# Moving two kinds of load in one engine's queue: the last pair's w_1 and its row of biases, in a two-layer attention and mixture-of-experts kernel

## The chip, the cores and the metric

The kernel runs on one core of a Trainium2 chip. The metric is the device time of one execution in microseconds (us). Five engines run side by side and meet at semaphores: PE (TensorE, matrix multiplies, with PEld its weight loads), DVE (VectorE), ACT (ScalarE), POOL (GpSimd) and SP (SyncE). In this kernel SP computes nothing: it waits for semaphores and issues every DMA, one after the other, in the order in which the program writes them.

## The reference, cut to what matters

`x` is 8 x 512 x 256. A cross-attention layer comes first (stage A of the kernel, and not touched). Then each of the 8 batch elements goes through the 2 best of 4 experts, each a whole encoder layer:

```
def _encoder_layer(x, iw, ib, ow, ob, l1w, l1b, l2w, l2b, n1w, n1b, n2w, n2b):
    qkv = x @ iw.T + ib                      # 16 heads of 16
    attn = softmax(q k^T / 4);  o = attn v
    o = o @ ow.T + ob
    x = layernorm(x + o, n1w, n1b)
    ff = relu(x @ l1w.T + l1b) @ l2w.T + l2b
    return layernorm(x + ff, n2w, n2b)
gate_logits = x.mean(axis=1) @ gate_w.T + gate_b      # top 2 of 4, softmax weights
out = x + sum over the two experts of weight * _encoder_layer(layernorm(x))
```

## The kernel before

Stage B runs over 16 pairs (batch element, expert). It is a software pipeline: iteration i does the attention of pair i in 32 steps, and between these steps the second half of pair i-1: the output projection, the first layernorm, the hidden layer (`w_1`, relu), the second matrix (`w_2`), the second layernorm, and the sum into `acc`. Matrix operands are kept as a high and a low part, and a product is the sum of three partial products. After iteration 15 there is no pair left to overlap with, and the second half of pair 15 runs by itself: the **tail**.

What comes between attention and projection: ACT copies the unnormalized outputs and the softmax sums of a group of four heads out of PSUM (`take_o`, L1178, into `o_raw`). SP then issues two DMAs for each group, `gather_o` (outputs to `o_flat`, L828) and `turn_sums` (sums to `z_turned`, L834). When two groups are there, DVE takes reciprocals (`invert_sums`, L1429), SP sends them to DRAM (`inverses_out`, L840, to `z_scratch`) and loads them back, spread over the partitions (`inverses_back`, L847, to `rz_b`). DVE multiplies (`divide`, L1435), ACT makes the high part (`o_high_part`, L1182), POOL the low part (`o_low_part`, L1252), and PE projects (`project`, L1053): for each tile of 128 rows first four products that need the high part alone, then two that need the low part.

`rows` holds the six rows of biases and layernorm weights of one expert (`load_rows`, L804, 768 KB since it is repeated over 128 partitions). Its first user in a pair is POOL's `add_out_bias` (L1271), which stands in POOL's program ahead of the second `o_low_part` of the pair:

```
            o_low_part(PAIRS - 1, 0)
            add_out_bias(PAIRS - 1)
            o_low_part(PAIRS - 1, 1)
```

`load_rows` waits for `acc_ready`, which DVE's `second_end` of the pair before raises (L1421), as the rows of that pair are read until then. `w_1` is loaded in two halves of 1 MB into `w_a` and `w_b` (`load_w_1`, L778, with the small `b_hid`, L801). It waits in the tail for `taken(PAIRS - 1, HID + 7)`: ACT has taken the last hidden chunk of pair 14 (L1204), so PE reads neither buffer any more. `w_2` (L807) follows in four loads. All of these go through SP's one queue, written by hand; there is no scheduler.

Of the kernel before, what the change touches and what calls it, by code (L numbers as in the profile page):

```python
# [26 lines left out]
T = S // P  # L27
# [7 lines left out]
PAIRS = B * TOPK  # L35
# [603 lines left out]
QK, V, PROJ, TURN_Y, HID, FF = 0, 4, 8, 12, 14, 22  # L639
# [27 lines left out]
def bank_of(n):  # L667
    return BANKS[n]


def slot_count(i, n):

    def up_to(last, ahead, behind):
        slots = [m for m, _ in ORDER if (ahead and m < PROJ) or (behind and m >= PROJ)]
        if last is not None:
            slots = slots[:slots.index(last) + 1]
        return len([m for m in slots if bank_of(m) == bank_of(n)])

    ahead, behind = up_to(None, True, False), up_to(None, False, True)
    if isinstance(i, int) and i <= 0:  # L680
        return (i + 1) * ahead + up_to(n, True, False)
    if isinstance(i, int) and i >= PAIRS - 1:
        return 2 * ahead + (PAIRS - 2) * (ahead + behind) + (i - PAIRS + 1) * behind + up_to(n, False, True)
    return (i - 1) * (ahead + behind) + (2 * ahead + up_to(n, True, True))


def stage_b(nc, dram, x2_dram, x2T_dram, w_dram, z_dram, out, keep):

    with ExitStack() as ctx:
# [6 lines left out]
        def sem(name):  # L696
            return ctx.enter_context(nc.semaphore("b_" + name))
# [56 lines left out]
        acc_ready, stored = sem("acc_ready"), sem("stored")  # L754
# [13 lines left out]
        def _(sp):  # L768
            def expert_of(i):
                return sp.value_load(index[:, bass.ds(i, 1)], min_val=0, max_val=E - 1)  # L770

            def whole(src, e):
                return src[bass.ds(e, 1)]
# [3 lines left out]
            def load_pieces(dst, e, first, n, landed):  # L777
                sp.dma_start(dst, whole(pieces, e)[:, first:first + n].rearrange(  # L778
                    "o k p h n -> p (o h) k n")).then_inc(landed, DMA)
# [5 lines left out]
            def load_v(e):  # L785
                sp.dma_start(w_b[:, :, :, 0:D].bitcast(F32), whole(pieces, e)[:, 2].rearrange(
                    "o p h (c n) -> p (o h) c n", c=C)).then_inc(v_w_in, DMA)
                sp.dma_start(b_v[:], whole(dram["b_v"], e).to_broadcast([P, D])).then_inc(v_w_in, DMA)
# [9 lines left out]
            def load_w_1(e, half):  # L798
                load_pieces((w_b if half else w_a)[:].bitcast(F32), e, 4 + 2 * half, 2, w_1_in[half])
                if half == 0:  # L800
                    sp.dma_start(b_hid[:], whole(dram["b_hid"], e).rearrange("o p n -> p (o n)")).then_inc(w_1_in[0], DMA)  # L801

            def load_rows(e):
                sp.dma_start(rows[:], whole(dram["rows"], e).to_broadcast([P, 6, D])).then_inc(rows_in, DMA)  # L804
# [8 lines left out]
            def load_sums(n):  # L813
                sp.dma_start(acc[:], out[bass.ds(n // TOPK, 1)].rearrange("o (t p) d -> p (o t) d", p=P)).then_inc(acc_in, DMA)

            def fill_stacks(g):
                rows_of = slice(32 * g, 32 * g + 32)
                for r in range(2):
                    for block_no, places in enumerate((((Q_HIGH, 1, 0), (K_HIGH, 1, 1)), ((Q_HIGH, 2, 0),), ((Q_LOW, 2, 0),))):
                        row = 64 * r + HD * block_no  # L820
                        for place, n, at in places:
                            sp.dma_start(stack[row:row + HD, 2 * g:2 * g + 2, at:at + n, :].bitcast(F32),
                                         qk_parts[rows_of, r, place:place + n, :].bitcast(F32)).then_inc(stack_in[g], DMA)

            def gather_o(n, g):
                sp.wait_ge(o_sb, n * GROUPS + (g + 1))
                row = 64 * (g % 2)
                sp.dma_start(o_flat[row:row + 64, g // 2, :], o_raw[0:P:2, g % 2, :]).then_inc(o_moved[g % 2], DMA)  # L828
                turn_sums(n, g)

            def turn_sums(n, g):
                if n * C + g // 2 - 1 > 0:
                    sp.wait_ge(z_inverted, n * C + g // 2 - 1)
                sp.dma_start(z_turned[32 * g:32 * g + 32, :], o_raw[1:P:VW, g % 2, :]).then_inc(z_moved[g % 2], DMA)  # L834

            def inverses_out(n, c):
                if n * C + c - 1 > 0:
                    sp.wait_ge(rz_in, (n * C + c - 1) * DMA)
                sp.wait_ge(z_inverted, n * C + (c + 1))
                sp.dma_start(z_dram[c].rearrange("h (a n) -> (h a) n", n=H * S // P),  # L840
                             rz_turned[64 * c:64 * c + 64, :]).then_inc(rz_moved, DMA)
# [12 lines left out]
            def store_sums(n):  # L854
                sp.dma_start(out[bass.ds(n // TOPK, 1)].rearrange("o (t p) d -> p (o t) d", p=P), acc[:]).then_inc(stored, DMA)

            def taken(i, n):
                sp.wait_ge(slot_taken[bank_of(n)], slot_count(i, n))
# [15 lines left out]
            def iteration(i, before, left):  # L874
                even = before % 2 == 0
                e_here = expert_of(i)
                if before:
                    e_last = expert_of(i - 1)
                if left > 2:
                    e_ahead = expert_of(i + 2)  # L880
                if before:
                    sp.wait_ge(st_mm, i * STEPS)
                    fill_stacks(3)
                    if before >= 2:
                        sp.wait_ge(acc_ready, (i - 1) * T)
                    if before >= 3 and not even:
                        store_sums(i - 2)
                    load_rows(e_last)
                    load_w_2(e_last, 0)
                    gather_o(i - 1, 3)  # L890
                    load_w_2(e_last, 1)
                    inverses_out(i - 1, 1)
                    inverses_back(i - 1, 1)
                shift_rows(i, 1)
                if before:
                    load_w_2(e_last, 2)
                if left > 1:
                    taken(i, QK + 3)
                if before:
                    load_w_1(e_last, 0)  # L900
                elif left > 2:
                    load_qk(e_ahead)
                if left > 1:
                    sp.wait_ge(qk_low, i * 4 + 8)
                    fill_stacks(0)
                gather_o(i, 0)
                if before:
                    load_w_2(e_last, 3)
                shift_rows(i, 2)
                if left > 1:  # L910
                    taken(i, V + 3)
                if before:
                    load_w_1(e_last, 1)
                elif left > 2:
                    load_v(e_ahead)
                if left > 1:
                    sp.wait_ge(st_mm, i * STEPS + 16)
                    fill_stacks(1)
                if before and not even:
                    if before >= 3:  # L920
                        sp.wait_ge(stored, (i - 1) // TOPK * DMA)
                    load_sums(i - 1)
                if left > 2 and even:
                    load_x2T(i + 2)
                if before:
                    taken(i, PROJ + 3)
                load_w_out(e_here)
                load_x2(i)
                gather_o(i, 1)
                inverses_out(i, 0)  # L930
                inverses_back(i, 0)
                shift_rows(i, 3)
                if before and left > 2:
                    taken(i, HID + 5)
                    load_qk(e_ahead)
                if left > 1:
                    sp.wait_ge(st_mm, i * STEPS + 24)
                    fill_stacks(2)
                if before and left > 2:
                    taken(i, HID + 7)  # L940
                    load_v(e_ahead)
                gather_o(i, 2)
                if left > 1:
                    shift_rows(i + 1, 0)

            in_order(iteration)(sp)
            e_last = expert_of(PAIRS - 1)
            gather_o(PAIRS - 1, 3)
            inverses_out(PAIRS - 1, 1)
            inverses_back(PAIRS - 1, 1)  # L950
            taken(PAIRS - 1, HID + 7)
            load_w_1(e_last, 0)
            load_w_1(e_last, 1)
            sp.wait_ge(acc_ready, (PAIRS - 1) * T)
            load_rows(e_last)
            for k in range(4):
                load_w_2(e_last, k)
            for t in range(T):
# [591 lines left out]
```

## Time and profile before

| | us |
|---|---|
| median of 3 runs (1964.9 to 1973.67) | 1969.43 |
| the profiled execution | 1965.04 |
| its span, first to last instruction | 1963.3 |
| busy: PE / DVE / ACT / POOL | 1688.8 / 1314.2 / 997.8 / 627.3 |

The span is what the trace covers; 1.7 us of the execution lie around it. Times in the trace count from the span's start. The busy times are sums over the whole span, of which the tail is the last 70 us.

### The profile page before, as it was taken

The numbers are of one execution on the slowest core, as the hardware profiler recorded it, in microseconds if no ns is written. First come the engines' busy times: TensorE is split into PE (matmuls) and PEld (weight loads), VectorE is DVE, ScalarE is ACT, GpSimd is POOL, SyncE is SP. The second block draws the span as 40 slices with busy tenths as digits, with TensorE's granted clock in tenths as the row PEclk, the third lists the DMA queues.
The fourth block names the chain that finished last, engine by engine and source line by source line (L and its number), as shares of the span: only waits on it lengthen the run. The fifth ranks groups of instructions, "written<-read, shape, count | busy, mean of one in ns | idle before, by whom it ended". The sixth has DMA issues, their size and how long they took to land.

```text
span 1963.3 us, 29371 instructions
## 1 busy us (share of the span) xinstructions
PE 1688.8 (86%) x10060; PEld 1004.3 (51%) x10060; DVE 1314.2 (67%) x2253; ACT 997.8 (51%) x1540; POOL 627.3 (32%) x594
## 2 busy tenths in 40 slices
PE   6888888824879999999899999989899999999856
PEld 1455555522325564646555464646555564645436
DVE  0577777733657778686776868676777768676624
ACT  3343444310546565656566565655556565655532
POOL 0244445411113332333333233332433332332224
PEclk9999999966879999999999999999999999999888
DMA  3244454526445666575555656565655655573420
GB/s 79 73 165 174 158 185 165 191 99 123 98 108 140 165 144 156 132 187 143 147 151 146 161 133 155 130 173 128 162 140 130 166 142 151 135 174 78 135 104 25
DMA packets 150676, 272.58 MB, mean 139 GB/s; under 512 B 26898, under 2 KB 65938, under 8 KB 148370
## 3 DMA queue, kind: packets, MB, share of 16 engines
q1 hardware_dynamic: 150546, 270.91, 51.3%
q8 instruction: 74, 1.21, 0.3%
q14 instruction: 56, 0.46, 0.1%
HBM read 164.41 MB, written 46.66 MB: 108 GB/s over the span
## 4 chain that ended last, share of the span: by engine, by line
PE 44%; DVE 12%; DMA 8%; issue 5%; ACT 3%; SPq 3%; POOL 3%; ACTq 0%; POOLq 0%; DVEq 0%
PE b_shared L1078 10%; PE b_shared L1094 9%; PE b_o L1040 7%; PE b_st L1025 7%; DVE neg_max L1373 6%; PE b_max L1005 6%; DMA z_turned<-o_raw 4%; DMA stack<-shift 2%; PE b_shared L1053 1%; DMA z_scratch<-rz_turned 1%; POOL qk_parts L1247 1%; PE b_shared L982 1%; DVE r L1380 1%; DVE stats_b L1376 1%; PE b_shared L1063 1%
## 5 line engine op out<-in xcount | busy, mean ns | idle before, releaser
L1373 DVE TENSOR_REDUCE neg_max<-b_max 128x2 f32<-128x1024 f32 x512 | 626.6, 1224 | 308.6 <-PE b_max L1005 303.7
L1217 ACT ACTIVATE prob_b<-b_st 128x1024 f32<-128x1024 f32 x512 | 525.4, 1026 | 462.0 <-PE b_st L1025 460.4
L1005 PE MATMUL b_max<-stack 48*128 48x512 f32 x1024 | 237.2, 459 | 67.3 <-DVE neg_max L1373 55.3
L1040 PE MATMUL b_o<-prob_b,v_aug 128*32 128x512 f32 x2048 | 278.5, 616 | 0.1
L1025 PE MATMUL b_st<-stack 49*128 49x512 f32 x1024 | 260.0, 503 | 17.4 <-ACT prob_b L1217 8.4
L1266 POOL TENSOR_TENSOR rstd_b<-var_eps_b,minus_half_b 128x1 f32<-128x1 f32 x128 | 91.4, 714 | 551.1 <-DVE var_eps_b L1379 551.1
L1259 POOL TENSOR_TENSOR hid_parts<-hid_full,hid_parts 128x512 fp32r<-128x512 f32 x128 | 168.4, 1316 | 179.5 <-ACT hid_full L1204 179.3
L1025 PEld LDWEIGHTS b_st<-stack 49*128 49x128 f32 x1024 | 97.8, 186 | 232.3 <-ACT prob_b L1217 108.2
L1094 PE MATMUL b_shared<-w,hid_parts 128*128 128x256 f32 x1536 | 202.2, 288 | 1.0 <-POOL hid_parts L1259 0.8
L1094 PEld LDWEIGHTS b_shared<-w,hid_parts 128*128 128x128 f32 x1536 | 190.7, 195 | 15.8 <-issue 14.4
L1005 PEld LDWEIGHTS b_max<-stack 48*128 48x128 f32 x1024 | 100.2, 191 | 132.7 <-DVE neg_max L1373 105.3
L1247 POOL TENSOR_TENSOR qk_parts<-qk,qk_parts 128x512 fp32r<-128x512 f32 x64 | 86.4, 1352 | 234.4 <-ACT qk_parts L1163 234.4
L1078 PE MATMUL b_shared<-act_parts,w_b 128*128 128x256 f32 x768 | 109.6, 294 | 24.5 <-ACT hid_full L1204 24.5
L238 PE MATMUL a_scores<-G,xnT 128*128 (+1 forms) x256 | 122.8, 603 | 7.2 <-ACT VW L365 6.8
L982 PE MATMUL b_shared<-x2T_b,w_a 128*128 128x512 f32 x384 | 111.1, 428 | 18.2 <-DMA x2T_b<-x2T_scratch 18.2
L1197 ACT ACTIVATE hid_parts<-b_shared,b_hid 128x256 fp32r<-128x256 f32 x256 | 108.3, 482 | 34.4 <-PE b_shared L1078 34.4
L416 POOL TENSOR_TENSOR attn<-attn,rz 128x384 f32<-128x384 f32 x32 | 46.9, 1467 | 237.9 <-DVE rz L481 237.9
L258 PE MATMUL a_bank<-VW,attnT 128*128 128x256 f32 x512 | 117.6, 383 | 1.1 <-ACT attnT L323 1.1
L1078 PEld LDWEIGHTS b_shared<-act_parts,w_b 128*128 128x128 f32 x768 | 99.6, 198 | 35.2 <-ACT hid_full L1204 31.6
L1204 ACT ACTIVATE hid_full<-b_shared,b_hid 128x256 f32<-128x256 f32 x256 | 109.4, 494 | 0.0
L1053 PE MATMUL b_shared<-w_out,act_parts 128*128 128x256 f32 x384 | 71.2, 319 | 44.2 <-DVE r L1393 21.5
L1078 PE MATMUL b_shared<-act_parts,w_a 128*128 128x256 f32 x768 | 108.5, 293 | 0.0
(122 smaller groups left out, 2108.1 us busy)
## 6 DMA issues: line engine op xcount, KB each, us to landing
w_a<-w_scratch SPq DMA_DIRECT2D x32, 1024.0 KB, 5.6
stack<-qk_parts SPq DMA_DIRECT2D x256, 128.0 KB, 4.8
w<-w_scratch SPq DMA_DIRECT2D x64, 512.0 KB, 5.4
w_scratch<-w_parts SPq DMA_DIRECT2D x48, 512.0 KB, 3.0
stack<-qk_parts SPq DMA_DIRECT2D x256, 64.0 KB, 4.2
w_b<-w_scratch SPq DMA_DIRECT2D x16, 1024.0 KB, 6.4
w_full<-in_w_all SPq DMA_DIRECT2D x48, 256.0 KB, 3.8
rows<-in_rows SPq DMA_DIRECT2D x16, 768.0 KB, 5.4
```

The source lines that it names most:

```text
L238: last = pe.matmul(score_banks[t % 2][:, half * 512:(half + 1) * 512], xnT[:, t % 2, c, :], G[:, c, half * 8:half * 8 + 8, bass.ds(b, 1), ...
L258: last = pe.matmul(out_bank[:, 0:D], attnT[:, m, :], VW[:, m, :], start=(m == 0), stop=(m == M - 1))
L982: last = pe.matmul(bank[:], w_a[:, a, c, u * P:(u + 1) * P], x2T[:, b, c, :], start=(c == 0 and (a, b) == (0, 0)), stop=(c == C - 1 and (a ...
L1005: last = pe.matmul(max_banks[:, k, :], q_stack[stack_rows(h, 0), h // 2, qc * P:(qc + 1) * P], k_stack[stack_rows(h, 0), h // 2, :], start ...
L1025: last = pe.matmul(st_banks[:, k, :], k_stack[stack_rows(h, 1), h // 2, kc * P:(kc + 1) * P], q_stack[stack_rows(h, 1), h // 2, :], start= ...
L1040: last = pe.matmul(o_bank[32 * j:32 * j + 32, :], v_aug[:, odd, kc, first:first + VW], prob[:, (s - 1 + j // 2) % RING, j % 2, :], start=( ...
L1078: last = pe.matmul(bank[:, m % 2 * D:(m % 2 + 1) * D], w_1[:, a, c, m % 4 * P:(m % 4 + 1) * P], act_parts[:, b, c, half * D:(half + 1) * D ...
L1094: last = pe.matmul(bank[:, 0:D], hid_parts[:, a, m, t * P:(t + 1) * P], w_2[:, b, m, :], start=(m == 0 and (a, b) == (0, 0)), stop=(m == M ...
L1204: last = act.activation(hid_full[:, n % 2, k * D:(k + 1) * D], bank[:, k * D:(k + 1) * D], ACT.Relu, bias=b_hid[:, m:m + 1])
L1217: act.activation(prob[:, s % RING, :, :].rearrange("p n q -> p (n q)"), st_banks[:].rearrange("p n q -> p (n q)"), ACT.Exp).then_inc(prob_ ...
L1259: pool.tensor_tensor(hid_parts[:, 1, 2 * q:2 * q + 2, half * D:(half + 1) * D], hid_full[:, n % 2, :].rearrange("p (m n) -> p m n", m=2), ...
L1373: dve.tensor_reduce(neg_max[:, g, qc, half:HG:2], max_banks[:], X, ALU.max, negate=True).then_inc(max_done, 1)
```

## The change

Only code for SP is edited, in two places. The loads of `w_1` for pair 15 move from the tail into iteration 15 (`left == 1`), ahead of the gather of group 2, with the wait that they had. In the tail, the wait for `acc_ready` and `load_rows` move ahead of `inverses_out` and `inverses_back`. The number of instructions and of DMAs stays the same.

```
                 if before and left > 2:
                     taken(i, HID + 7)
                     load_v(e_ahead)
+                if left == 1:
+                    taken(i, HID + 7)
+                    load_w_1(e_here, 0)
+                    load_w_1(e_here, 1)
                 gather_o(i, 2)
                 if left > 1:
                     shift_rows(i + 1, 0)
@@
             e_last = expert_of(PAIRS - 1)
             gather_o(PAIRS - 1, 3)
+            sp.wait_ge(acc_ready, (PAIRS - 1) * T)
+            load_rows(e_last)
             inverses_out(PAIRS - 1, 1)
             inverses_back(PAIRS - 1, 1)
-            taken(PAIRS - 1, HID + 7)
-            load_w_1(e_last, 0)
-            load_w_1(e_last, 1)
-            sp.wait_ge(acc_ready, (PAIRS - 1) * T)
-            load_rows(e_last)
             for k in range(4):
                 load_w_2(e_last, k)
```

SP's order at the end of iteration 15, before (each row is a line of the kernel, what is issued, and the semaphores it waits for; ISA rows compute addresses):

```order
L851 DMA stack<-shift 2x2x512 [waits b_shift_sb]
L828 DMA o_flat<-o_raw 64x512 [waits b_o_sb]
L834 DMA z_turned<-o_raw 32x1x64 [waits b_z_inverted]
L770 TENSOR_LOAD index
L770 ISA x2
```

The same place now:

```order
L851 DMA stack<-shift 2x2x512 [waits b_shift_sb]
L778 ISA [waits b_slot_taken1]
L778 DMA w_a<-w_scratch 128x4x512
L801 ISA
L801 DMA b_hid<-in_b_hid 128x8
L778 ISA
L778 DMA w_b<-w_scratch 128x4x512
L828 DMA o_flat<-o_raw 64x512 [waits b_o_sb]
L834 DMA z_turned<-o_raw 32x1x64 [waits b_z_inverted]
L770 TENSOR_LOAD index
```

The wait for the hidden chunk and three loads now stand ahead of group 2's gather and sums.

SP's order in the tail, before, from the gather of group 3 on:

```order
L828 DMA o_flat<-o_raw 64x512 [waits b_o_sb]
L834 DMA z_turned<-o_raw 32x1x64 [waits b_z_inverted]
L840 DMA z_scratch<-rz_turned 64x64 [waits b_z_inverted,b_rz_in]
L847 DMA rz_b<-z_scratch 128x1x512 [waits b_rz_moved,b_o_ready]
L778 ISA [waits b_slot_taken1]
L778 DMA w_a<-w_scratch 128x4x512
L801 ISA
L801 DMA b_hid<-in_b_hid 128x8
L778 ISA
L778 DMA w_b<-w_scratch 128x4x512
L804 ISA [waits b_acc_ready]
L804 DMA rows<-in_rows 128x1536
```

The same place now:

```order
L828 DMA o_flat<-o_raw 64x512 [waits b_o_sb]
L834 DMA z_turned<-o_raw 32x1x64 [waits b_z_inverted]
L804 ISA [waits b_acc_ready]
L804 DMA rows<-in_rows 128x1536
L840 DMA z_scratch<-rz_turned 64x64 [waits b_z_inverted,b_rz_in]
L847 DMA rz_b<-z_scratch 128x1x512 [waits b_rz_moved,b_o_ready]
L807 ISA
L807 DMA w<-w_scratch 128x2x512
```

The rows stood behind the inverses' way out and back and the three loads for `w_1`; now they stand ahead of the inverses, with nothing but the last gather and sums before them, and `w_2` follows the inverses directly.

## Rows read from the trace of the kernel before

**Rows 1.** The page: the span.
```profile
span 1963.3 us, 29371 instructions
```

**Rows 2.** The chain that ended last, tail: start us, us, what.
```profile
1894.59 2.16 DMA z_turned<-o_raw
...
1897.44 1.71 DMA z_scratch<-rz_turned
...
1902.47 10.24 DMA rows<-in_rows
...
1912.84 2.34 POOL x_b L1271
1915.18 1.23 POOL act_parts L1252
...
1916.45 0.81 PE b_shared L1053 x2
...
1960.69 0.48 DVE acc L1421
```

**Rows 3.** Timeline, all engines, 1878 to 1906: start us, us, instruction, [idle before <-releaser].
```profile
1879.18 0.90 ACT L1204 ACTIVATE hid_full<-b_shared,b_hid 128x256 f32<-128x256 f32 x2
...
1893.55 0.48 DVE L1421 SCALAR_TENSOR_TENSOR acc<-r,weight,acc 128x256 f32<-128x256 f32 x1
1893.89 0.62 ACT L1182 CAST act_parts<-o_flat 128x512 fp32r<-128x512 f32 x1
...
1894.58 1.26 POOL L1252 TENSOR_TENSOR act_parts<-o_flat,act_parts 128x512 fp32r<-128x512 f32 x1 [1.66 <-ACT act_parts L1182]
1894.59 0.61 SPq L834 DMA_DIRECT2D z_turned<-o_raw  x1
...
1901.62 0.66 SPq L778 DMA_DIRECT2D w_b<-w_scratch  x1
...
1903.17 0.69 DVE L1435 TENSOR_TENSOR o_flat<-o_flat,rz_b 128x512 f32<-128x512 f32 x1 [5.80 <-DMA rz_b<-z_scratch]
1903.89 0.62 ACT L1182 CAST act_parts<-o_flat 128x512 fp32r<-128x512 f32 x1 [9.39 <-DVE o_flat L1435]
...
1904.61 1.19 PE L1053 MATMUL b_shared<-w_out,act_parts 128*128 128x256 f32 x4 [11.28 <-issue]
```

**Rows 4.** The tile rows, whole span: its 16 loads, issue to landing.
```profile
DMA to landing us min/median/max: 4.4/5.4/10.2
```

**Rows 5.** Timeline of SP, 1714 to 1730, an earlier iteration: issue, us, what.
```profile
1715.71 5.20 SPq L822 DMA_DIRECT2D stack<-qk_parts  x8
1721.40 0.36 SPq L804 DMA_DIRECT2D rows<-in_rows  x1
...
1725.04 0.62 SPq L807 DMA_DIRECT2D w<-w_scratch  x1
1729.16 0.50 SPq L840 DMA_DIRECT2D z_scratch<-rz_turned  x1
```

**Rows 6.** DMA issues, 1725 to 1730: count, KB, us from issue to landing.
```profile
w<-w_scratch SPq DMA_DIRECT2D x1, 512.0 KB, 6.0
z_scratch<-rz_turned SPq DMA_DIRECT2D x1, 16.0 KB, 2.1
```

**Rows 7.** DMA issues, 1900 to 1902: the two halves of w_1 in the tail.
```profile
w_a<-w_scratch SPq DMA_DIRECT2D x1, 1024.0 KB, 5.4
w_b<-w_scratch SPq DMA_DIRECT2D x1, 1024.0 KB, 9.2
```

**Rows 8.** Stretches of PE: us, busy (x), granted clock, DMA share, GB/s.
```profile
1884.00:1892.00 8.00, 7.87 (x61) 1.00 0.00 0
1931.49:1957.10 25.61, 21.68 (x176) 1.00 0.03 11
```

**Rows 9.** Timeline of PE, 1926 to 1946: the same 24 matmuls at two clocks.
```profile
1926.97 5.02 PE L1078 MATMUL b_shared<-act_parts,w_a 128*128 128x256 f32 x24
...
1942.07 2.99 PE L1078 MATMUL b_shared<-act_parts,w_a 128*128 128x256 f32 x24
```

More of the change, by code:

```diff
@@ L941, in iteration @@
                     load_v(e_ahead)
+                if left == 1:
+                    taken(i, HID + 7)
+                    load_w_1(e_here, 0)
+                    load_w_1(e_here, 1)
                 gather_o(i, 2)
@@ L948, in _ @@
             gather_o(PAIRS - 1, 3)
+            sp.wait_ge(acc_ready, (PAIRS - 1) * T)
+            load_rows(e_last)
             inverses_out(PAIRS - 1, 1)
             inverses_back(PAIRS - 1, 1)
[L951 to L955, printed above, removed]
             for k in range(4):
```

## The prediction, made before the changed kernel was run

> **What bounds the kernel now.** I started from the page, which gives the span [rows 1], and went straight to the chain of waits, since the edits lie in the last 85 us. In the tail nothing overlaps, so whatever stands on the chain there is paid in full. The chain [rows 2] is to be read from left to right: the last sums reach `z_turned`, their reciprocals go out to `z_scratch`, then the chain leaves the inverses and follows SP's queue to one load, `rows`, which takes 10.24 us to land. Only then POOL adds the bias (2.34 us), makes the low part of o (1.23 us), and PE starts the last two of the first six projection matmuls at 1916.45. From there to the last DVE instruction at 1960.69 the chain holds compute and no load.
>
> The timeline of all engines [rows 3] shows what else was ready. The inverses were back at 1903.17, when DVE divides; ACT had made the high part by 1904.51, and PE did the four matmuls that need it at 1904.61 to 1905.80. Then PE waited for POOL, and POOL for the rows. Two paths therefore meet at 1916.45: the rows' path, which was last, and the inverses' path, which had been ready long before. What the change is worth is the distance between them, plus or minus what the change does to the second.
>
> Why the rows were late: they were issued at 1902.47, behind two 1 MB loads [rows 2, 7], and landed after 10.24 us where the median of the sixteen is 5.4 and the fastest 4.4 [rows 4].
>
> **What the new end of the wait is.** I put the inverses' path together as if the rows were there in time. DVE starts at 1903.17 and ACT at 1903.89. For the group before, POOL began its low part 0.69 us after ACT began the high part (1894.58 against 1893.89), so here it can begin at 1904.58 [rows 3]. From POOL's start to PE's last two matmuls it was 1.27 us (1916.45 less 1915.18) [rows 2]; so PE would start them at 1905.85, and its four earlier matmuls are done at 1905.80 and do not hold this up. The distance to 1916.45 is 10.60 us. That is the whole gain if the inverses are not touched.
>
> **The rows' new time.** SP has issued the last `z_turned` by 1895.20 [rows 3]. It then waits for `acc_ready`, which DVE's sum at 1893.55 has raised by 1894.03, so the wait is over when SP comes to it. Between the end of the `w_b` issue (1902.28) and the rows' issue (1902.47) there were 0.19 us [rows 2, 3], so the rows go out at 1895.39. With the fastest landing, 4.4 us, they are there at 1899.8, with the median at 1900.8. POOL's addition ends 2.34 us and some 0.1 us of waiting later, at 1902.2 to 1903.2, ahead of 1904.58. The addition and the load are hidden, and stay so until the load takes over 6.7 us (1904.58 less 2.44 less 1895.39 = 6.75).
>
> **What the rows cost the inverses.** This is the unknown: the same queue now carries 768 KB ahead of the 16 KB of inverses. The issue itself costs nothing, as SP is waiting for the reciprocals until 1897.44 anyway. The transfer may cost. The trace has one case close to it: a `w_2` load issued at 1725.04 and landed after 6.0 us, at 1731.0, and the inverses issued at 1729.16 landed after 2.1 us, at 1731.3 [rows 5, 6]; alone they needed 1.71 us [rows 2]. So the small transfer came in right behind the large one, about 0.2 to 0.3 us later. If it does so here, it lands at about 1900.0 with the fastest rows and 1901.0 with the median, where it landed at 1899.15 before: 0.85 or 1.85 us lost. If the rows are through by then, nothing is lost. Those loads of rows were issued behind eight stack loads [rows 5], while here the queue holds only a gather and the sums, which land at 1896.75 [rows 2]. Hence I lean to the near end and take 0.3 us.
>
> The Trainium skill (DMA: Bandwidth & Descriptors, section Queues, rings and completion order) says that on each DMA engine the descriptors of one queue are consumed in order, and that the increment which reports a transfer lands only after every earlier write of that engine. By this the inverses cannot be reported ahead of the rows; the rows at 1731.0 and 1731.3 agree [rows 5, 6]. By that rule the gain would be 9.75 us with the fastest rows and 8.75 with the median; without it, 10.6.
>
> **What moving w_1 costs and frees.** ACT frees the buffers with the instructions that end at 1880.08 [rows 3]; SP then issues three loads. One of them took 0.66 us to issue, with 0.19 us to the next [rows 2, 3], so three are about 2.6 us as an estimate, and group 2's gather goes out at about 1882.7. Behind it in SP's queue stand only group 2's sums and the tail. Nobody needs group 2's gather and sums before the reciprocal of groups 2 and 3, which waits for group 3's sums at 1896.75 [rows 2]. The two halves took 5.4 and 9.2 us while rows and `w_2` were sharing the engines [rows 7]; by these they land by about 1891.5 even so, over 5 us before. The DMA engines were idle there, 0.00 in 1884 to 1892 [rows 8]. So this costs nothing; without that cover each further us of the w_1 loads would be a us on the chain. It gives nothing by itself either: no matmul waits for `w_1` in the tail now. The `w_2` loads follow the inverses as the other loads did, and the first use of either weight moves with the chain.
>
> **The clock.** After the restart PE runs at the lower of its two levels: the same 24 matmuls take 5.02 us at 1926.97 and 2.99 us at 1942.07 [rows 9]. From 1931.49 on the granted clock is 1.00 [rows 8], 2.4 GHz. PE's idle time in front of it falls from two stretches to about one, but work after the restart is the same in order and spacing, so the return should come as long after the restart as before. I put this at 0, with 1 us to either side for where it happens to fall.
>
> **Sum.** 10.6 - 0.3 = 10.3 us. The profiled execution took 1965.04 us, so it would take 1954.7. The median of the three runs lies 4.4 us higher, at 1969.43, and the tail is in both, so I predict 1959.1 us for the median, 0.52% less. About half a per cent, 9.8 us, is what a measurement of this kernel can tell from no change, as the three runs span 1964.9 to 1973.67.
>
> **Rivals.**
> - *The rows hold back the inverses.* For it is the pair at 1731.0 and 1731.3; against it, that here the queue ahead is nearly empty. The loss is 0.85 to 1.85 us by the rows' usual landing, and 6.6 us if they took the 10.2 us of the slowest [rows 4] (landing 1905.6, inverses about 0.2 later against 1899.15). Gains of 9.75, 8.75 and 4.0 us: 1959.7, 1960.7, 1965.4. Chance 0.33, nearly all of it within half a per cent. The rule of the Trainium skill named above (DMA: Bandwidth & Descriptors, Queues, rings and completion order) is the mechanism of this rival; the pair at 1731.0 and 1731.3 agrees with it.
> - *The change does not do what it says*, because something else than the rows holds PE until 1916: for instance POOL's low part waits for a thing that the profile puts down to the rows. Against it: DVE, ACT and PE's first four matmuls were through by 1905.8, and the addition began 0.13 us after the rows landed. 1969.4, chance 0.03.
> - *Slower: the w_1 loads stand ahead of the last sums.* If 2 MB issued from 1880.1 on were still in the queue when the sums go out at 1894.6, the reciprocal waits for them. It decides from 1907.1 on, 10.3 us after 1896.8: w_1 would need 27 us to land. At 40 us, to 1920, the kernel would be 13 us slower, 1982. The idle engines and 9.2 us for the slower half [rows 7, 8] are against it. Chance 0.03.
> - *The clock comes back late.* From the place where it rose, PE has 21.68 us of work left [rows 8]; at half clock each us of it costs 0.68 more (5.02 / 2.99 - 1), at most 14.7 us. If it never rose, the kernel would end 14.7 - 10.3 = 4.4 us slower, 1973.8; coming back 3 us late costs up to 2 us, 1961.1. Nothing in the trace asks for it. Chance 0.03.
>
> **How the numbers follow.** The forecast, a gain of 10.3 us (own range 9.8 to 10.6, 1958.8 to 1959.6), has the remaining 0.58. It and the first rival lie within 2 us of one another; what sets the range is the spread of medians, -4.5 to +4.2 us in the three runs, and the slowest rows. 1954.5 to 1965.5 takes in both; I give 1954 to 1966. Since the forecast sits just above the half per cent, small things decide its side: of its 0.58 I count 0.48 as faster, and 0.07 of the first rival by the run-to-run spread, so 0.55 faster; same are the rest of both (0.10 and 0.26), the third and the clock (0.03 each), 0.42; slower is the w_1 rival, 0.03.
>
> **What the profile after would show.** The rows issued at about 1895.4 and landed by 1900.8; the addition of POOL done before DVE's division; the inverses landing between 1899.15 and 1901; PE's two matmuls at about 1906.1; the chain in the tail running through `rz_b` and no longer through `rows`; no wait for `w_1`, or of the reciprocal for group 2. A PE start later than 1908, or a matmul of the hidden layer waiting for a load, would make the prediction wrong.

## The result

| | us |
|---|---|
| predicted, with its range | 1959.1 (1954 to 1966) |
| changed kernel, median of 12 runs | 1953.87 (1942.53 to 1959.69) |
| kernel before, median of 12 runs beside it | 1963.82 (1954.67 to 1974.81) |
| ratio to before, 95% interval | 0.9935 (0.9911 to 0.9958) |
| profiled execution and its span | 1942.53 and 1940.8 |

Faster by 0.65%, with an interval of 0.42 to 0.89%; 0.52% had been forecast. The measured median lies 0.13 us below the range. The twelve runs of the kernel before include the three on which the prediction was based. One run of the kernel before, beside the experiments, took 3005.65 us and is counted in no ratio and no mean below.

The profile after shows the chain in the tail as it was forecast. The page's span and the chain of waits (start us, us, what; the lines of the computing engines have numbers one higher than before):

```profile
span 1940.8 us, 29371 instructions
```

```profile
1880.61 0.59 ACT o_raw L1179
...
1881.81 2.20 DMA z_turned<-o_raw
...
1884.71 1.86 DMA z_scratch<-rz_turned
...
1886.64 3.85 DMA rz_b<-z_scratch
...
1890.61 0.70 DVE o_flat L1436
...
1892.03 1.29 POOL act_parts L1253
...
1893.36 0.81 PE b_shared L1054 x2
...
1938.15 0.48 DVE acc L1422
```

Beside [rows 2], `rows` has left the chain and the inverses' way back, `rz_b`, has taken its place. A timeline of all engines shows when the rows were asked for and when POOL could use them:

```profile
1882.66 0.34 SPq L804 DMA_DIRECT2D rows<-in_rows  x1
...
1886.54 2.34 POOL L1272 TENSOR_TENSOR x_b<-x_b,rows 128x1024 f32<-128x1024 f32 x1 [3.49 <-DMA rows<-in_rows]
```

POOL is done with the bias at 1888.88 (1886.54 + 2.34), 1.7 us before DVE gets the inverses at 1890.61. The DMA issues of 1882.6 to 1885.5 (count, KB, us to landing), to be held against [rows 4]:

```profile
rows<-in_rows SPq DMA_DIRECT2D x1, 768.0 KB, 3.7
z_scratch<-rz_turned SPq DMA_DIRECT2D x1, 16.0 KB, 1.9
```

The rows landed after 3.7 us, faster than any of the sixteen before. The inverses needed 1.86 us where they had needed 1.71 us, so 0.15 us of the 0.3 allowed for.

Absolute times of the two profiles can't be compared: the last copy of o out of PSUM starts at 1880.61 here and at 1893.40 in the profile before, though up to it the engines that compute have the same instructions in the same order. In the chain of waits before:

```profile
1893.40 0.59 ACT o_raw L1178
```

The **distance** from that copy to PE's last two matmuls of the first projection tile can: 1893.36 - 1880.61 = 12.75 us against 1916.45 - 1893.40 = 23.05 us, 10.3 us less. From the copy to the end of the span it is 60.2 us against 69.9, 9.7 us less. The remaining 12.8 us of the 22.5 us between the two spans lie ahead of the edit: from ACT's last hidden chunk of pair 14, for which the first moved load waits, to the copy it is 14.22 us in both profiles (1866.39 to 1880.61, and 1879.18 to 1893.40).

### The profile page after: what moved, and what is told of

Read it like the earlier page. It is cut to its first block, busy times and chain, and to the rows that moved or that the text cites. A ratio compares the mean times of both kernels' runs of the same rounds, so it can differ in the third digit from the quotient of the medians.

```text
span 1940.8 us, 29371 instructions
## 1 busy us (share of the span) xinstructions
PE 1679.9 (87%) x10060; PEld 996.4 (51%) x10060; DVE 1314.6 (68%) x2253; ACT 998.0 (51%) x1540; POOL 627.7 (32%) x594
## 4 chain that ended last, share of the span: by engine, by line
PE 45%; DVE 12%; DMA 8%; issue 5%; ACT 4%; POOL 2%; SPq 2%; ACTq 0%; POOLq 0%; DVEq 0%
PE b_shared L1079 10%; PE b_shared L1095 10%; PE b_o L1041 7%; PE b_st L1026 7%; DVE neg_max L1374 6%; PE b_max L1006 6%; DMA z_turned<-o_raw 4%; DMA stack<-shift 2%; PE b_shared L1054 1%; DMA z_scratch<-rz_turned 1%; PE b_shared L983 1%; DVE r L1381 1%; POOL qk_parts L1248 1%; DVE stats_b L1377 1%; PE b_shared L1064 1%
## 5 line engine op out<-in xcount | busy, mean ns | idle before, releaser
L416 POOL TENSOR_TENSOR attn<-attn,rz 128x384 f32<-128x384 f32 x32 | 46.9, 1467 | 237.9 <-DVE rz L481 237.9
L258 PEld LDWEIGHTS a_bank<-VW,attnT 128*128 128x128 f32 x512 | 96.0, 192 | 14.0 <-ACT attnT L323 1.7
```

The source lines that it names most:

```text
L258: last = pe.matmul(out_bank[:, 0:D], attnT[:, m, :], VW[:, m, :], start=(m == 0), stop=(m == M - 1))
```

## The experiments

Three questions: which of the two moves gives the gain, whether a load ahead of the inverses really holds them back, and where the part of the measured time that the tail does not explain comes from. A last experiment shortens what the change left on the chain. The distance is the one just named; ratios are to the kernel before, run beside each.

**The w_1 loads alone.** In the changed kernel the rows go back behind the inverses:

```
             gather_o(PAIRS - 1, 3)
-            sp.wait_ge(acc_ready, (PAIRS - 1) * T)
-            load_rows(e_last)
             inverses_out(PAIRS - 1, 1)
             inverses_back(PAIRS - 1, 1)
+            sp.wait_ge(acc_ready, (PAIRS - 1) * T)
+            load_rows(e_last)
```

> Only the w_1 loads move; the rows stay behind the inverses' way back. I measure from ACT's last copy of o (the copy into o_raw in the tail) to PE's last two matmuls of the first projection tile: 23.05 us before, 12.75 us with the whole change. Theory (the rows' own landing sets it): the rows go out right behind the inverses' load, 0.2 us after that issue, and land some 5.4 us later as w_a did from that place; with 2.44 us of POOL's addition and 1.27 us of its low part the distance is about 15.4 us, a gain of 7.7 us, ratio about 0.996. Rival (what counts is only that the rows stand ahead of the inverses): 23 us, no change, ratio 1.000.

Ratio 0.9957 (0.9924 to 0.9991), distance 15.67 us. Its chain of waits:

```profile
1886.96 0.59 ACT o_raw L1179
...
1892.85 0.63 SPq L847
...
1893.68 5.20 DMA rows<-in_rows
...
1899.02 2.34 POOL x_b L1272
1901.35 1.23 POOL act_parts L1253
...
1902.63 0.81 PE b_shared L1054 x2
```

The rows are on the chain again, but go out 0.2 us behind the inverses' load instead of behind 2 MB more, and land in 5.20 us instead of 10.24. So taking w_1 out of the way is by itself worth 23.05 - 15.67 = 7.4 us of distance in these profiles (63.0 us from the copy to the end); the rival, that only the place ahead of the inverses counts, falls.

**The rows alone.** In the kernel before only the rows move; w_1 stays in the tail, behind the inverses:

```
             gather_o(PAIRS - 1, 3)
+            sp.wait_ge(acc_ready, (PAIRS - 1) * T)
+            load_rows(e_last)
             inverses_out(PAIRS - 1, 1)
             inverses_back(PAIRS - 1, 1)
             taken(PAIRS - 1, HID + 7)
             load_w_1(e_last, 0)
             load_w_1(e_last, 1)
-            sp.wait_ge(acc_ready, (PAIRS - 1) * T)
-            load_rows(e_last)
```

> Only the rows move ahead of the inverses; w_1 stays in the tail behind them. Theory (w_1 is needed by no one until long after, and moving it neither costs nor gives): distance 12.75 us as with the whole change, no matmul of the hidden layer waits for w_a or w_b, ratio about 0.995 (a gain of 10.3 us). Rival (the early w_1 is part of the gain): the first hidden matmul waits for a load, the distance is the same but the tail after it is 2 us or more longer than with the whole change.

Ratio 0.9945 (0.9919 to 0.9972), distance 12.98 us, and the hidden layer waits for no load. The chain of waits:

```profile
1889.84 0.59 ACT o_raw L1178
...
1893.90 2.30 DMA z_scratch<-rz_turned
...
1896.27 3.67 DMA rz_b<-z_scratch
...
1902.82 0.81 PE b_shared L1053 x2
```

From the copy to the end it is 59.9 us. This is the whole gain with half the change. Either move takes the rows out from behind w_1; moving the rows does it fully, and once that is done moving w_1 adds nothing.

**More ahead of the inverses.** The changed kernel with w_2 ahead of them as well:

```
             load_rows(e_last)
+            for k in range(4):
+                load_w_2(e_last, k)
             inverses_out(PAIRS - 1, 1)
             inverses_back(PAIRS - 1, 1)
-            for k in range(4):
-                load_w_2(e_last, k)
```

> The whole change, and the four w_2 loads (2 MB) also ahead of the inverses: the load that stands ahead of them in the queue goes from 768 KB to 2.75 MB. Theory of queue order (a small transfer is reported right behind what was issued before it): the inverses land when w_2 has, about 5.6 us later than with the whole change, distance about 18.3 us, gain over before about 4.7 us, ratio about 0.9975. Rival (small transfers pass, so the rows would not have cost anything at any size): only the issues of w_2 delay them, 1.5 us, distance about 14.2 us, gain 8.8 us, ratio about 0.9955.

Ratio 0.9998 (0.9971 to 1.0025), distance 19.72 us: the gain is gone but for 3.3 us of the distance, and no difference in time can be measured. Chain of waits and DMA issues:

```profile
1895.07 0.59 ACT o_raw L1179
...
1899.95 0.54 SPq L807
...
1900.60 7.57 DMA z_scratch<-rz_turned
...
1908.23 3.69 DMA rz_b<-z_scratch
...
1914.79 0.81 PE b_shared L1054 x2
```

```profile
rows<-in_rows SPq DMA_DIRECT2D x1, 768.0 KB, 4.1
z_scratch<-rz_turned SPq DMA_DIRECT2D x1, 16.0 KB, 7.6
```

The 16 KB of inverses, 1.71 us by themselves, take 7.57 us with 2.75 MB issued ahead of them. The prediction had this order as its first rival, and it holds here: the last load of `w_2`, issued at 1899.95, lands after 8.0 us, at about 1907.95, and the inverses at 1908.17, right behind it. That agrees with the rule of the Trainium skill (DMA: Bandwidth & Descriptors, section Queues, rings and completion order), by which the increment that reports a transfer lands after every earlier write of the engine. It cost more than the 5.6 us that I had expected, 7.0 us against the changed kernel's distance: 5.7 us in the queue (7.57 - 1.86) and 1.4 us because SP is still issuing `w_2` when the reciprocals are ready, less 0.2 us on the way back. In the changed kernel the same order is at work. In its profile the inverses go out at 1884.71, some 1.7 us before the rows land, and land at 1886.57, when POOL has just begun with the rows (1886.54). In its two later profiles and in that of the rows alone they land within 0.04 us of POOL's start as well. The way out then takes 1.83 to 2.14 us in the changed kernel and 2.30 us with the rows alone, 0.1 to 0.6 us more than by itself.

**The kernel before again, and the changed kernel again**, both unedited, to see what differs from one execution to the next.

> The kernel before, unchanged, with a profile of its own. Theory (the time ahead of the tail differs from one execution to the next, with the number of stretches at the lower clock, and the three runs of before were drawn high): ratio 1.000 within its interval, median near 1965, not near 1969; the tail of its profile again has the distance 23.05 us from ACT's last copy of o to PE's last two matmuls of the first projection tile, while the start of that copy differs from 1893.4 by several us, up to 13. Rival (the code ahead of the tail runs the same each time, and the change made it faster in some way): the copy starts at 1893 again within 2 us.

> The changed kernel, unchanged, with a profile of its own. Theory: ratio about 0.995 (the tail's 9.7 us), distance 12.75 us again within 0.3 us; the copy starts anywhere between 1880 and 1896. Rival (the change gains upstream as well): the copy starts at 1881 again and the ratio is 0.9935 or lower.

The kernel before, against itself: 1.0007 (0.9981 to 1.0034), median 1967.77, and not near 1965 as expected; the 23 runs beside it have a median of 1964.57. So medians of twelve runs of one kernel lie up to 4 us apart (1963.82 and 1967.77). Its distance was 22.24 us (the rows landed in 9.40 us this time). The changed kernel: 0.9946 (0.9919 to 0.9973), median 1953.68, distance 13.32 us, 0.3 us outside what was expected. From the chains of waits, the kernel before and then the changed one:

```profile
1903.28 0.59 ACT o_raw L1178
...
1912.38 9.40 DMA rows<-in_rows
...
1925.52 0.81 PE b_shared L1053 x2
```

```profile
1889.42 0.59 ACT o_raw L1179
...
1893.50 2.14 DMA z_scratch<-rz_turned
1895.70 4.16 DMA rz_b<-z_scratch
...
1902.74 0.81 PE b_shared L1054 x2
```

Against the first profile of the kernel before, the inverses lost 0.43 us on the way out and 0.3 us on the way back (4.28 us from the issue to DVE's start, and 3.96). The copy of o starts at 1893.40 and 1903.28 in two executions of the very same kernel, and at 1880.61 and 1889.42 in two of the other. In the other experiments above it starts at 1886.96, 1889.84 and 1895.07. So 12.8 us lie within what executions of one kernel differ by there, and they lie ahead of the first instruction that the change moves. The rival of a gain upstream falls by the runs: the means of all runs are 10.7 us apart, with 2.4 us to either side, and the tails of all profiles of the two kernels 9.6 us, which leaves about 1 us for everything ahead of the tail, no more than the error.

What differs there is seen in the clock. Each run lists its mean granted clock: of the changed kernel's first twelve, the fastest (1942.53) had 0.955 and the slowest (1959.69) 0.947, and over the twelve time and clock go together with a correlation of -0.93 (in the other sets -0.67 to -0.97). One place where they part are the same twelve matmuls at the same place of the program, after the same idle time; from the timelines of PE, the kernel before and then the changed one:

```profile
1415.43 2.42 PE L1078 MATMUL b_shared<-act_parts,w_b 128*128 128x256 f32 x12 [1.48 <-ACT hid_full L1204]
```

```profile
1414.42 1.68 PE L1079 MATMUL b_shared<-act_parts,w_b 128*128 128x256 f32 x12 [1.47 <-ACT hid_full L1205]
```

The granted clock of the stretches around them (us, PE busy, granted clock, DMA share, GB/s), in the same order:

```profile
1416.00:1420.00 4.00, 4.00 (x24) 0.57 0.36 96
```

```profile
1414.00:1418.00 4.00, 3.58 (x28) 1.00 0.65 207
```

In the first it went to its lower level (1.2 GHz) after the pause, in the second it stayed at the upper one (2.4 GHz), and the matmuls took 0.74 us less. It is not the kernel that decides this: in the second profiles the same twelve took 1.68 us in the kernel before and 2.88 us in the changed one. Added up over stretches of 4 us, up to ACT's last hidden chunk of pair 14, the clock was at its lower level for about 167 us in the first profile of the kernel before and for about 143 us in that of the changed one. At 0.40 us lost in each of them (1 - 2.99 / 5.02 [rows 9]) the 24 us are, as an estimate, 9.6 of the 12.8 us. What makes the clock fall in one execution and not in another stays open.

**A shorter way for the sums.** What is left on the chain is the way of the inverses, 1881.81 to 1890.61. In `o_raw` each sum stands 16 times already, in the odd partitions, so for the last two groups of the last pair they can be loaded straight to where they are used:

```
+            def spread_sums(n, g):
+                row = 64 * (g % 2)
+                sp.wait_ge(o_ready, n * C + 1)
+                sp.dma_start(rz[row:row + 64, :], o_raw[1:P:2, g % 2, :]).then_inc(rz_in, DMA)
...
+            def divide_by_sums(n):
...
+                for at in (slice(0, 2 * P), slice(2 * P, S)):
+                    step(dve.reciprocal(rz[:, at], rz[:, at]))
+                    dve.tensor_tensor(o_flat[:, 1, at], o_flat[:, 1, at], rz[:, at], ALU.mult).then_inc(o_ready, 1)
```

ACT's and POOL's parts go by the same halves, and the bias row that POOL adds is loaded by itself in iteration 15.

> The whole change, and for the last two groups of the last pair the sums no longer go through z_turned, z_scratch and rz_b: they are loaded from o_raw straight into rz (each stands there 16 times already), DVE takes 128 x 512 reciprocals in two halves and multiplies, ACT and POOL follow by halves, and the out-projection's bias row is loaded by itself in iteration 15, so that POOL's addition is done early. If the inverses' way is all that is left on the chain, the distance is about 7.5 us (the reciprocal of 256 columns is an estimate of 2.0 us from 0.55 us for 64 columns), 5.2 us less than with the whole change, a gain of 15 us over before, ratio about 0.992. Rival (another wait comes at once, for the rest of the rows or for the first half of the tiles): distance 10 us or more, ratio about 0.994.

Ratio 0.9928 (0.9904 to 0.9953), median 1951.96, distance 7.82 us. From the timeline of all engines:

```profile
1885.62 0.59 ACT L1192 COPY o_raw<-b_o 128x512 f32<-128x512 f32 x1 [1.19 <-PE b_o L1051]
...
1889.70 1.75 DVE L1460 RECIPROCAL rz_b<-rz_b 128x256 f32<-128x256 f32 x1 [3.45 <-DMA rz_b<-o_raw]
1891.49 0.42 DVE L1461 TENSOR_TENSOR o_flat<-o_flat,rz_b 128x256 f32<-128x256 f32 x1
...
1892.45 1.62 PE L1067 MATMUL b_shared<-w_out,act_parts 128*128 128x256 f32 x6 [6.89 <-issue]
```

The last two of the six matmuls start at 1893.44. The distance is 4.9 us shorter, where 5.2 had been expected. No other wait came in its place: the six matmuls of the fourth tile start 16.8 us after the copy, and 21.8 us after it in the changed kernel. Whether the kernel is faster than the changed one the ratios don't tell, so both ran once more, side by side.

> The kernel with the sums loaded straight to where they are needed, a second time, next to the changed kernel on the same chip. Its distance from ACT's last copy of o to PE's last two matmuls of the first projection tile was 7.8 us against 12.75 and 13.3. Theory (those 5 us are on the chain): ratio to the kernel before about 0.992, 0.0025 below that of the changed kernel. Rival (the tail after PE's restart gives half of it back through the clock, 48.9 us in its first profile against 46.9 to 49.2 elsewhere): no difference that can be measured between the two.

> The changed kernel a third time, beside the one above on the same chip: ratio about 0.9945, distance 12.7 to 13.4 us.

The shorter way: 0.9952 (0.9927 to 0.9976), median 1955.71, distance 7.80 us. The changed kernel: 0.9952 (0.9922 to 0.9983), median 1953.31, distance 13.01 us. The ratios show no difference, as the rival had it. Over all runs the shorter way has a mean of 1951.8 us (23 runs) and the changed kernel 1954.5 us (33), 2.7 us apart with some 3 us to either side by two standard errors. The profiles can tell more, as the spread ahead of the tail drops out of them: from the copy to the end of the span it is 56.7 and 57.2 us with the shorter way, against 60.2, 62.5 and 60.6 in the changed kernel. So 4 us in the mean of these five profiles reach the end of the span; in the run times this is not shown.

## Why the prediction was wrong

**The step that failed is the base.** The prediction made the sum against the profiled execution, 1965.04 - 10.3 = 1954.7, and then added 4.4 us because the median of the three runs stood at 1969.43, and laid the range about that with the spread of the same three. Those three were drawn high. The kernel before had a median of 1963.82 in the twelve runs of the result (1962.25 in the nine that were new), and over the 99 that the comparisons count (those beside each set of kernels, and its repeat) its mean is 1965.2, with single runs from 1953.2 to 1979.7. By that mean the term of 4.4 us measured 0.2 us, and by the median of the twelve -1.2 us. The profiled execution stood in the middle, and 1954.7 is 0.8 us from the measured 1953.87. That it stood there was luck: the second profile of the same kernel took 1976.42. The 4.4 us put the forecast too high and the lower end of the range 0.13 us above the result; the changed kernel's later medians, 1953.68 and 1953.31, lie below it too. A range for the median of a new sample has to hold the base's own uncertainty, and three runs that spread over 9 us leave it at several us.

**The gain.** 10.3 us were forecast. The tail of the profiles gives 10.3 us by the distances of the first pair of profiles and 8.9 by those of the second (22.24 - 13.32). From the copy to the end of the span it is 69.9 and 71.4 us in the two profiles of the kernel before, and 60.2, 62.5 and 60.6 in the three of the changed one, 9.6 us apart in the mean. The means of all runs are 1965.2 and 1954.5 (33 runs of the changed kernel), 10.7 us apart, with 2.4 us to either side by two standard errors. The ratio of the result, 12.8 us at face value (0.65% of 1963.8), has an interval of 8.2 to 17.5 us that holds all of these; its repeats gave 0.9946 and 0.9952.

**The rows' new time.** Forecast: issued 0.8 us after the last sums, landing after 4.4 to 5.4 us, hidden as long as it takes under 6.7. Measured: 0.85 us after, and 3.7 us to landing, 4.0 and 3.7 in the later profiles. Hidden, and faster than forecast.

**What the rows cost the inverses.** Forecast 0.3 us between 0 and 1.85; measured 0.15 us in the first profile, 0.7 in the second and 0.4 in the third, out and back. The size came out, but not by the way on which it rested. "If the rows are through by then, nothing is lost" did not happen: in the four profiles with nothing but the rows ahead the inverses went out before the rows had landed and were reported right behind them, as the first rival had it. The loss was small because the rows landed after 3.7 to 4.2 us. By the rival's reckoning even 4.4 us, the fastest of before, would have cost 0.85 us. A landing that fast was not forecast, so the 0.3 us was right in part by luck. The experiment with w_2 ahead shows the size with 2 MB more in the queue: 5.9 us (7.57 - 1.71) for a 16 KB transfer.

**Moving w_1** was to cost and give nothing. DMA issues of the two halves in iteration 15 of the changed kernel:

```profile
w_a<-w_scratch SPq DMA_DIRECT2D x1, 1024.0 KB, 5.4
w_b<-w_scratch SPq DMA_DIRECT2D x1, 1024.0 KB, 8.6
```

The second was issued at 1869.02 and landed at 1877.6, 4 us before the last sums went out; the rival on that wait stayed unmet. Group 2's gather, now behind them, took 8.2 us to land where it had taken 2.6, and nobody waited for it. "It gives nothing by itself" was wrong: beside the moved rows it gives nothing, as the kernel with the rows alone shows, but by itself it gives 7.4 us of distance, since the rows no longer stand behind 2 MB.

**The clock after the restart** was put at 0 with 1 us to either side. Stretches of PE from its restart to the end of the span (us, busy, granted clock, DMA share, GB/s) in the two profiles of before and then the two of the changed kernel:

```profile
1916.45:1963.30 46.85, 32.85 (x220) 0.83 0.04 13
```

```profile
1925.52:1974.70 49.18, 34.35 (x220) 0.78 0.04 12
```

```profile
1893.36:1940.80 47.44, 34.13 (x220) 0.79 0.09 33
```

```profile
1902.74:1951.90 49.16, 33.96 (x220) 0.78 0.09 31
```

46.9 and 49.2 us before, 47.4 and 49.2 after: no difference between the kernels can be seen here, but executions of one kernel differ by 2.3 us, and the profile from which I worked had the shortest of the four. As far as four profiles can show it, the term was right in its middle and too narrow in its bounds.

## What to carry to other kernels

Where two paths meet at one instruction, the gain from moving one load is the distance between them, and a single trace gives it to within some 1.5 us here (10.3 against 8.9). Turn it into a time through the ratio to a base that is well known: three runs that differ by half a per cent do not give one, and the profiled execution is one more draw beside them. In SP's queue here a small transfer on the critical path waited for what was left of the loads issued ahead of it: 0.1 to 0.6 us behind 768 KB issued some 2 us earlier, 5.9 us behind 2.75 MB.

## What the runs showed of the hardware that I had not expected

Up to the last copy of o PE, DVE, ACT and POOL have the same instructions in eight of the profiles, and the copy starts anywhere from 1880.6 to 1903.3 in them, 1.2% of the span. Whether the clock falls after a pause of 1.5 us at a given place is not the same from one execution to the next: at the place near 1415 it fell in one profile of the kernel before and stayed up in the other, and the changed kernel has profiles of both kinds too. And a reciprocal of 128 x 256 took DVE 1.75 us where one of 64 x 64 took 0.55, 3.2 times as long for four times the columns.
